# Level-0 aggregation in another chunk order, and one-source convolutions with all differences on GpSimd

## The edit

The level-0 chunks are ordered by axis first and pair second, and a column chunk waits for the stores of the row chunks of its own pair, now four chunks further back; all loads of the running maximum are issued one chunk ahead. In a convolution with one source (conv0, d0, c1, c2) GpSimd makes all four differences, and VectorE none. The added tensor (d0 and c2) is loaded with its border columns, so that eight rows are one run of 8 x 130 elements rather than eight runs of 128, and the addition reads the inner 128 columns.

```diff
@@ conv3x3
-    by_pool = [(j, s) for j in (1, 2) for s in range(ns)] + [(0, s) for s in range(ns)]
+    alone = ns == 1
+    by_pool = [(j, s) for j in ((1, 2, 0, 3) if alone else (1, 2)) for s in range(ns)] + [(0, s) for s in range(0 if alone else ns)]
...
-        more = [sb(f"add{k}", [P, 2, RB, W]) for k in range(2)] if add is not None else None
+        more = [sb(f"add{k}", [P, 2, RB, W + 2]) for k in range(2)] if add is not None else None
...
-                reach(sp, last_v, (k - SLABS + 1) * ns)
+                if not alone:
+                    reach(sp, last_v, (k - SLABS + 1) * ns)
...
-                            sp.dma_start(more[k % 2][half(f), m], add[p, half(m), 1 + r:1 + r + RB, 1:W + 1])\
+                            sp.dma_start(more[k % 2][half(f), m], add[p, half(m), 1 + r:1 + r + RB, :])\
...
-                    a, b, op = ((d0, d2, ALU.subtract), (d1, d2, ALU.add), (d2, d1, ALU.subtract))[j]
+                    a, b, op = ((d0, d2, ALU.subtract), (d1, d2, ALU.add), (d2, d1, ALU.subtract), (d3, d1, ALU.subtract))[j]
...
-                pe.wait_ge(last_v, (k + 1) * ns)
+                if not alone:
+                    pe.wait_ge(last_v, (k + 1) * ns)
...
-                    dve.tensor_tensor(o, o, more[k % 2][:], ALU.add).then_inc(added, 1)
+                    dve.tensor_tensor(o, o, more[k % 2][:, :, :, 1:W + 1], ALU.add).then_inc(added, 1)
...
-            last_difference(0)
+            if not alone:
+                last_difference(0)
...
-                if there(k + 1):
+                if there(k + 1) and not alone:
                     last_difference(k + 1)
@@ Agg
-        for e in range(c - (c % 4) - 4, c - (c % 4)):
+        for e in range(c - (c % 4) - 8, c - (c % 4) - 4):
             reach(sp, self.j_stored[e % 2], 16 * (e // 2 + 1))
...
             self.sp_store(sp, c - 1)
-            if c % 4 == 0:
-                self.sp_load_j(sp, c)
         if c + 1 < len(self.chunks):
             self.sp_load_x(sp, c + 1)
-            if (c + 1) % 4:
-                self.sp_load_j(sp, c + 1)
+            self.sp_load_j(sp, c + 1)
@@ aggregate_large
-        chunks = [Chunk(l, p, (axis,), h1, xj, q) for p in range(PAIRS) for axis in range(2) for q in range(4)]
+        chunks = [Chunk(l, p, (axis,), h1, xj, q) for axis in range(2) for p in range(PAIRS) for q in range(4)]
```

## The computation

```python
def _mr_xj(x, K):
    ...
    def make_body(axis):
        def body(xj, s):
            xr = jnp.roll(x, s, axis=axis)
            dist = jnp.sum(jnp.abs(x - xr), axis=1, keepdims=True)
            m = (dist < thr).astype(x.dtype)
            return (jnp.maximum(xj, (xr - x) * m), None)
        return body
    xj = jnp.zeros_like(x)
    xj, _ = lax.scan(make_body(2), xj, jnp.arange(0, H, K))
    xj, _ = lax.scan(make_body(3), xj, jnp.arange(0, W, K))
    return xj

hx = _conv(x, p['conv0_w'], p['conv0_b'], 1)                     # conv0
...
residual = _conv(d, p['d0_w'], p['d0_b'], 1)
return x + residual                                              # d0, adds x
...
out1 = relu(_bn(_conv(x, conv1_w, 1), ...)) * nm1                # c1, multiplied by a gate
out2 = _bn(_conv(out1, conv2_w, 1), ...) * nm2                   # c2, multiplied by a gate,
return relu(out2 + residual)                                     # and adds c1's input
```

## Baseline

| | us |
|---|---|
| time, median of 3 runs | 7184.2 (7184.01 to 7198.22) |
| the profiled execution's own time | 7202.03 |
| its span | 7200.2 |
| VectorE busy | 5325.5 (74%) |
| TensorE busy | 5239.9 (73%) |
| ScalarE busy | 4307.2 (60%) |
| GpSimd busy | 3963.1 (55%) |

### Profiler output for the unedited kernel

One profiled execution on the slowest core, in us unless ns is written; L12 is line 12 of the kernel. 1 busy time (PEld: TensorE's weight loads), 2 busy tenths in 40 slices (PEclk: granted clock), 3 DMA queues, 4 the chain that ended last, 5 costly groups with the idle time before them and its releaser, 6 DMA issues. The chain is left out here.

```text
span 7200.2 us, 88278 instructions
## 1 busy us (share of the span) xinstructions
PE 5239.9 (73%) x30006; PEld 1851.6 (26%) x30006; DVE 5325.5 (74%) x5895; ACT 4307.2 (60%) x4626; POOL 3963.1 (55%) x1456
## 2 busy tenths in 40 slices
PE   8896777677777677789767775325798657688797
PEld 2672111111111111123411112112233222254462
DVE  6114999899999899956289975635787377687795
ACT  2225999899999899967189972111122312345657
POOL 6562999899999899800089922114575244300000
PEclk9998999999999999999899997757899888899898
DMA  6557111111113100077610042322337879944445
GB/s 196 170 197 232 24 24 24 47 71 24 24 24 47 47 36 36 12 195 198 136 51 12 1 104 65 50 35 73 116 114 210 240 213 246 249 116 148 166 125 196
DMA packets 889458, 773.04 MB, mean 107 GB/s; under 512 B 448402, under 2 KB 777896, under 8 KB 867064
## 3 DMA queue, kind: packets, MB, share of 16 engines
q1 hardware_dynamic: 846712, 755.00, 37.8%
q10 hardware_dynamic: 42368, 13.17, 0.9%
HBM read 486.65 MB, written 281.36 MB: 107 GB/s over the span
## 5 line engine op out<-in xcount | busy, mean ns | idle before, releaser
L1369 POOL TENSOR_TENSOR ag_D<-ag_X 128x2048 f32<-128x2048 f32 (+15 forms) x920 | 2818.4, 3096 | 838.0 <-DMA ag_X<-h 724.7
L1433 PE MATMUL ag_slot<-ag_S,ag_w 128*128 128x512 bf16 x4960 | 1499.5, 385 | 832.4 <-DVE ag_J L1473 765.4
L1473 DVE TENSOR_TENSOR ag_J<-ag_J,ag_slot 128x1024 f32<-128x1024 f32 x1220 | 1431.9, 1215 | 84.4 <-DMA ag_J<-xj 47.3
L1483 DVE SCALAR_TENSOR_TENSOR ag_J<-ag_slot,ag_J 128x1024 f32<-128x1024 f32 (+11 forms) x1660 | 1460.6, 932 | 0.0
L1400 ACT ACTIVATE ag_slot<-ag_D 128x1024 f32<-128x1024 f32 x1240 | 1271.1, 1025 | 164.4 <-DVE ag_J L1483 99.1
L1384 ACT ACTIVATE ag_A<-ag_D 128x2048 f32<-128x2048 f32 x620 | 1174.2, 1894 | 0.0
L1433 PEld LDWEIGHTS ag_slot<-ag_S,ag_w 128*128 128x128 bf16 x4960 | 282.4, 97 | 2263.9 <-DVE ag_J L1473 1367.1
L1426 PE MATMUL ag_dist<-ag_A,ag_given 128*32 128x512 f32 x4960 | 662.6, 607 | 23.2
L1392 ACT ACTIVATE ag_S<-ag_dist,ag_limit 128x512 bf16<-128x512 f32 x620 | 470.6, 759 | 1.1 <-PE ag_dist L1426 1.1
L305 POOL TENSOR_TENSOR c_v<-c_slab 128x1152 f32<-128x1152 f32 x96 | 243.2, 2561 | 392.4 <-DMA c_slab<-r 206.2
L316 PE MATMUL dc_mids<-dc_v,dc_w_sum 64*64 64x512 f32 (+2 forms) x2304 | 231.5, 559 | 134.7 <-DVE dc_w_sum L453 134.7
(11 more groups left out here) (228 smaller groups left out, 8457.0 us busy)
## 6 DMA issues: line engine op xcount, KB each, us to landing
ag_X<-h SPq DMA_DIRECT2D x18, 2048.0 KB, 12.9
xj<-ag_J SPq DMA_DIRECT2D x18, 2048.0 KB, 7.4
c_mul<-gated SPq DMA_DIRECT2D x128, 256.0 KB, 8.8
wa_x<-r SPq DMA_DIRECT2D x128, 256.0 KB, 2.9
u<-wa_x SPq DMA_DIRECT2D x128, 256.0 KB, 2.4
mn_x<-u SPq DMA_DIRECT2D x64, 512.0 KB, 5.5
cpe_band<-in_band SPq DMA_DIRECT2D x16, 1792.0 KB, 8.5
gr_hj<-h SPq DMA_DIRECT2D x168, 128.0 KB, 2.9
```

The source lines that it names most:

```text
L1369: pool.tensor_tensor(self.tile_part(self.d[u % self.DEPTH][:], u, piece), self.span(g, axis, there, there + hi - lo), self.span(g, axis, l ...
L1433: mm = self.nc.tensor.matmul(self.slot[v % self.SLOTS][:, b, :], self.w[:, weights + 2 * h + b, :], self.s[u % 3][:], start=False, stop=Tr ...
L1473: dve.tensor_tensor(best, best, new, ALU.max).then_inc(self.dve_steps, 1)
L1483: dve.scalar_tensor_tensor(out=best, in0=self.slot_part(v, lo, hi), scalar=-1.0, in1=best, op0=ALU.mult, op1=ALU.max)\
```

## Forecast, written ahead of the run

VectorE was taken to bound the level-0 aggregation, and several engines and DMA, all near their limit, the four one-source convolutions. Savings of 47 + 35 + 10 + 6 + 4 = 102 us gave 7085 us, range 7055 to 7125.

## Timing with the edit

The changed kernel takes 7106.77 us (median of 4 runs, 7105.27 to 7111.4); the kernel before took 7191.03 us beside it (median of 4 runs, 7184.01 to 7198.22).

What follows compares the result with a forecast made beforehand.

Steps and rivals of the forecast that it cites:

- The aggregation's term: Level-0 aggregation, two turns from rows to columns: nearly all 47.3 us of VectorE's idle time for the reload goes, -47 us.
- the 55 us booked for them: The four one-source convolutions: -35 for the second masked one, -10 for d0, -6 for the first masked one, -4 for conv0.
- Conv0 was forecast at -4 us: Conv0: an earlier start takes 4 us off.
- GpSimd's fourth subtraction: One-source convolutions: four per unit take 9.9 us at conv0's speed, below TensorE's 10.7; 11.7 at d0's, expected to fall.
- the way to the other side: First three convolutions: GpSimd at 3.1 us per subtraction adds about 18 us each, fourth's DMA gain eaten, 7191 us; slower 0.02.
- at most -10: d0: one subtraction per unit leaves nearly full VectorE, TensorE still needs about 170 us; at most 10 us less.
- the first masked convolution at -6: First masked convolution: one subtraction per unit leaves nearly full VectorE, TensorE still needs about 170 us; at most 6 us less.
- their own premise: d0 and first masked convolution: VectorE busy 165 of 185 and 166 of 180 us, TensorE needing about 170 either way.
- The term that was too large: Second masked convolution, DMA saturated: longer runs save 31 us of DMA time, slightly more in the span, -35 us.
- the 31: Second masked convolution: the added 16.8 MB take 57 us of DMA time in 4,160-byte runs instead of 88 in 512-byte runs.

## Looking back

### Why the prediction was right, and where a term was off

The forecast was 7085 us, range 7055 to 7125; measured were 7106.77 us, 84 us less than the 7191.03 of before, where the terms had summed to 102. The aggregation's term was right in mechanism and size. The four convolutions gave less than the 55 us booked for them: 32 by the medians (84 less the 52 of the new order alone), or 37 if the falls of the convolutions' two parts, each made alone, are added. That the total came so near is in part luck, because by the traces one of the convolutions' terms was too large and two were too small.

The main cause of the gain is the turn of the level-0 aggregation. There VectorE had waited twice for 23.7 us while the last row chunk was stored and the first column chunk was loaded over it; with the rows of both pairs first, that load goes out 130 us ahead, and at pair 0's turn the wait is 0.19 us and no longer for the load. The new order alone took the kernel from 7190.87 to 7138.59 us (ratio 0.9927, 0.991 to 0.9944), and the stretch of the aggregations from 3532.9 to 3483.6 us. The forecast of 47 us, all idle time that had the reload as its releaser, held: 47.5 us in the trace of the whole change.

Conv0 was forecast at -4 us from an earlier start, and gave -4.2 (201.1 to 201.8 us in the four traces with the edit, 205.0 to 205.6 in the three without): VectorE sums the weights for TensorE without a subtraction ahead (the memset that follows them in its order starts at 22.2 us, 31.7 before), and from the first join (VectorE's putting together of a unit's output columns) to the last the stage takes 154.5 us as before.

GpSimd's fourth subtraction was expected not to bind, because its subtractions would grow quicker once VectorE's own was gone. They did: the mean fell from 2.48 to 2.12 us in conv0 and from 2.91 to 2.57 in d0, so the way to the other side, GpSimd at 3.1 us, did not come. In conv0's units every other VectorE operation has at most one input in SBUF. The instructions on conv0's slab in the kernel before (count: shortest/median/longest ns, first and last start):

```profile
L305 POOL TENSOR_TENSOR conv0v<-conv0slab x48: 2099/2130/3291, 23.4 to 183.0; 128x1152 f32<-128x1152 f32 x48
...
L386 DVE TENSOR_TENSOR conv0v<-conv0slab x16: 1357/3254/3265, 23.4 to 181.0; 128x1152 f32<-128x1152 f32 x16
```

and in the kernel after:

```profile
L307 POOL TENSOR_TENSOR conv0v<-conv0slab x64: 2101/2116/2143, 23.5 to 180.9; 128x1152 f32<-128x1152 f32 x64
```

Undisturbed, the subtraction takes 1.36 us on VectorE and 2.10 on GpSimd; side by side they took up to 3.27 and 3.29. Alone on GpSimd, all 64 took 2.10 to 2.14. So the fourth difference cost GpSimd 134 - 118 = 16 us in conv0, where sixteen times 2.48 would have been 40, and TensorE stayed the engine that sets the pace. The Trainium skill, "SBUF — State Buffer", section "Who interferes with whom", says that a VectorE instruction with two SBUF inputs contends with a GpSimd instruction that reads SBUF, and that it is an exclusive lock and no sharing. The longest durations fit this: 3.27 us is more than VectorE's own 1.36, and less than 1.36 + 2.10.

By the traces two terms were too small: d0 was forecast at "at most -10" and gave -15.2 (196.0 to 198.6 us in the three traces with both of its parts, 208.7 and 211.2 in the two with neither), the first masked convolution at -6 and gave -11.8 (181.9 to 188.6 us in the four kernels that make all differences on GpSimd, 193.7 to 197.9 in the three that do not). Both bounds were tighter than their own premise: down to the 170 us that TensorE needs, windows of 185 and 180 leave 15 and 10. The earlier start had been booked for conv0 only; in d0 it was worth 5.4 us as well (from the end of the convolution before to d0's first join, 32.3 and 26.9 us). The rest of d0 came from both parts: its 15 units took 170.3 us before; with GpSimd making all differences as the only edit 167.0, with DMA at 1.02 and VectorE waiting 30.7 us for the added tensor; with the added tensor in runs of 4160 bytes as the only edit 164.9, with VectorE busy for 154; with both 160.5.

The term that was too large is the second masked convolution: -35 us forecast, from 31 us of DMA time saved "and slightly more in the span". The traces of the two kernels gave -19.3, and three traces with 512-byte runs against three with long runs 15.9 and 14.9 us per unit, so 15 us for the 15 units compared. The size of the saving in DMA time came out. The queue of the loads and stores in the stage's 283 us before (packets, MB, share of 16 engines):

```profile
q1 hardware_dynamic: 46472, 69.79, 99.4%
```

and in its 264 us after:

```profile
q1 hardware_dynamic: 17828, 70.12, 94.6%
```

Its packets took 281 us and then 250, 31 us less. That the 31 was met is in part luck: the forecast had set the bytes of the whole stage (53 and 16.8 MB) against the 265 us of DMA time of a window of 255 us, in which 251 GB/s moved 64 MB; with the whole stage's 281 us the same sum gives 281 - 177 - 57 = 47 us. The failing step was to carry DMA's busy time over into the span one to one, as if nothing stood under it. With gate and added tensor held three deep and the gate loaded for three units only, and the room in DMA that this brought (share 0.81), a unit still took 13.6 us: VectorE's operations and its wait for ScalarE are 201.4 of the 203.9 us of 15 units. From 15.9 to 13.6 are about 35 us for 15 units: what was forecast for cheaper packets is what this stage gave once DMA hardly held it. Cheaper packets do not go that far: with everything loaded a unit takes 14.7 to 15.2 us, and loading gate and added tensor a unit earlier lengthened the landing from 11 to 18 us and left the time where it was (a unit 15.2 us, the kernel 7104.96).

The falls of the stages compare one trace of each kernel, and the traced execution of the kernel before took 11 us more than its median. So the falls of the four convolutions, 51 us together by these traces, stand above the 32 to 37 that the medians leave them, and each is good to several us only. That the second masked convolution gave far less than 35 does not hang on this.

What stays open is what limits DMA in that stage: 273 GB/s at a share of 0.98, where the first masked convolution moved 284 at 0.93. No run here took the packets' kinds apart beyond the run length.

### What to carry to other kernels

Where a running result goes through DRAM between two passes, put another tile's first pass between a tile's store and its reload, and issue the reload a whole chunk ahead: the idle time that has the reload as its releaser is the gain, if the engine that waits is the busy one. In a stage with several nearly full resources, cost a repair against the next limit under it, not against the resource's own saving: in the second masked convolution 31 us less of packet time shortened 15 units by 15 us. Moving a two-input operation from VectorE to a GpSimd that already works beside it can cost GpSimd less than its measured mean says, because that mean contains the waits of the two for each other.

### What the runs showed of the hardware

A higher busy share of DMA did not go with more bytes moved: 267 to 273 GB/s went with 0.98 and 0.99 in the second masked convolution, 282 to 284 with 0.93 in d0 and in the first masked one. Loads issued one unit earlier, into a DMA busy at 0.98, took longer to land (medians of 10.6 and then 18.4 us for the added tensor), and the stage became no faster. Loading a quarter of the second masked convolution's traffic in runs of 4160 bytes instead of 512 made its unit 6% shorter (15.9 to 14.9 us).

A VectorE operation with both inputs in SBUF and a GpSimd subtraction lengthen each other where they meet. In conv0 the subtraction of 1152 elements takes 1.36 us on VectorE and 2.10 on GpSimd undisturbed, and side by side at most 3.27 and 3.29. The addition of 2048 elements takes 2.29 us undisturbed and 3.86 on average in the three-deep kernel, where it mostly fell beside the subtractions, so relieving a wait there can turn into a collision.
